# Other places for the steps of softplus, gate and projections in a selective-scan loop, and another prologue

## The diff under test

No stage's computation is altered. The changes are these.

- PE multiplies the tile `ones` by itself into an unused bank at several places of the prologue (`warm`); nobody reads the result. For that the memset of `ones` goes first on DVE.
- The load of x is cut into batch 0 (early) and batches 1 to 3 (behind the loads of the first layer's weights), with a semaphore of its own.
- `taps`, which multiplies the convolution's taps into the projection's weights on POOL, works in halves, and each half of the convolution waits for its own.
- In the prologue ACT does the logarithm of softplus and the copy of its linear part before more of the silu of step 1.
- In the loop `rows` goes ahead of the last but one `sum_y` of the step before, `dt_in` moves from s = 2 to 1, and `z` from s = 0 to 2, behind `dt_in`. ACT's stages move with them: `rows_copy` from s = 1 to 0, `dt_abs` from 3 to 2, `z_copy` from 1 to 4, `norm_log` from 2 to 3, and `conv_exp` and `conv_log` of half 0 one state later. The waits for the shared banks are turned round to fit: `z` waits for `dt_abs`, and the output projection and the convolution wait for `z_copy`.
- `sum_y` stands at s = 5, 7, 8, 11, 12, 14 in place of 5, 6, 8, 10, 12, 14, and behind the convolution of that state.

```diff
@@ -142,7 +142,7 @@
         S = {n: sem(n) for n in (
-            "pre_loaded", "x_loaded", "in_loaded0", "in_loaded1", "w_pre", "w_post", "wload", "rows_stored", "out_done",
+            "pre_loaded", "x_loaded", "x_rest", "in_loaded0", "in_loaded1", "w_pre", "w_post", "wload", "rows_stored", "out_done",
             "chunk0", "chunk1", "chunk2", "chunk3", "chunk4", "chunk5",
@@ -880,7 +880,7 @@
             for dst, src in ((ctx_sb[:, :], ctxT), (pw1[:, :], pre_w1), (pw2[:, :], pre_w2)):
                 sp.dma_start(dst, src).then_inc(S["pre_loaded"], 16)
             for dst, src in ((par[:, :, :], params.rearrange("l p k -> p l k")), (fn[:, :], fnorm),
-                             (h[:, :, PREP:TOK], xT.rearrange("d (b t) -> d b t", b=BATCH))):
+                             (h[:, 0, PREP:TOK], xT[:, 0:SEQ])):
                 sp.dma_start(dst, src).then_inc(S["x_loaded"], 16)
             def load_in(l):
@@ -906,6 +906,7 @@
                 src = x_dram[n % 2:n % 2 + 1, 2 * CHUNK * c:2 * CHUNK * (c + 1), :].broadcast_to([128, 2 * CHUNK, TOK])
                 sp.dma_start(bc[:, g % RING], src).then_inc(S["chunk%d" % (g % RING)], 16)
             load_in(0)
+            sp.dma_start(h[:, 1:, PREP:TOK], xT[:, SEQ:].rearrange("d (b t) -> d b t", b=BATCH - 1)).then_inc(S["x_rest"], 16)
             load_pre(0)
             load_post(0)
             load_in(1)
@@ -983,6 +984,8 @@
             def square(n):
                 act.wait_ge(S["h_ready"], n + 1)
+                if n == 1:
+                    act.wait_ge(S["x_rest"], 16)
                 wait(act, S["ms_ready"], n)
                 A(sq[:, :], h[:, n % BATCH, :], ACT.Square).then_inc(S["sq_ready"], 1)
@@ -1134,11 +1137,11 @@
             dt_poly(0)
             dt_mask(0)
             conv_relu(1, 0)
+            dt_log(0)
             conv_exp(1, 0)
-            dt_log(0)
+            dt_relu(0)
             conv_log(1, 0)
             conv_sigmoid(1, 0)
-            dt_relu(0)
             dt_copy(0)
             da0_of(0, 0)
             da0_of(0, 1)
@@ -1157,16 +1160,18 @@
                                 da0_of(T + 1, ahead - STATES)
                     if s == 0 and head:
                         square(T + 2)
-                    if s == 1 and tail:
+                    if s == 0 and tail:
                         rows_copy(T + 1)
+                    if s == 1 and tail and (T + 1) % BATCH == 0:
+                        diagonal((T + 1) // BATCH)
+                    if s == 2 and tail:
+                        dt_abs(T + 1)
+                    if s == 3 and tail:
+                        dt_exp(T + 1)
+                    if s == 3 and head:
+                        norm_log(T + 2)
+                    if s == 4 and tail:
                         z_copy(T + 1)
-                    if s == 2 and tail and (T + 1) % BATCH == 0:
-                        diagonal((T + 1) // BATCH)
-                    if s == 2 and head:
-                        norm_log(T + 2)
-                    if s == 3 and tail:
-                        dt_abs(T + 1)
-                        dt_exp(T + 1)
                     if s == 4 and head:
                         norm_exp(T + 2)
                     if s == 5 and tail:
@@ -1178,8 +1183,9 @@
                         dt_log(T + 1)
                     if s in (7, 11) and head:
                         conv_relu(T + 2, s // 11)
+                    if s in (8, 11) and head:
                         conv_exp(T + 2, s // 11)
-                    if s in (8, 13) and head:
+                    if s in (9, 13) and head:
                         conv_log(T + 2, s // 13)
                     if s in (9, 13) and head:
                         conv_sigmoid(T + 2, s // 13)
@@ -1203,11 +1209,11 @@
         @block.vector
         def _(V):
+            V.memset(ones[:, :], 1.0 / DIM).then_inc(S["consts"], 1)
             V.memset(hn[:, 0:TAPS - 1], 0.0).then_inc(S["consts"], 1)
             for i, value in enumerate((-SMALL, GUARD, -3.0 ** 0.5 / 4)):
                 V.memset(consts[:, i:i + 1], value).then_inc(S["consts"], 1)
             V.memset(da0[:, :, 0:1], 0.0).then_inc(S["consts"], 1)
-            V.memset(ones[:, :], 1.0 / DIM).then_inc(S["consts"], 1)
             V.memset(xd[XROWS:XROWS + RANK + 1, :], 1.0).then_inc(S["consts"], 1)
             V.wait_ge(S["p_e"], 1)
             V.tensor_scalar(ec[:, 0, 0:256], ec[:, 0, 0:256], BIG, 1.0, ALU.min, ALU.add).then_inc(S["p_w"], 1)
@@ -1383,8 +1389,11 @@
             def taps(l):
                 pool.wait_ge(S["in_loaded%d" % (l % 2)], 32 * (l // 2) + 32)
-                pool.tensor_tensor(wtap[:, l % 2], wtap[:, l % 2], win[:, l % 2, 0:INNER].rearrange("p (o e) -> p o e", o=1)
-                                   .broadcast_to([128, TAPS, INNER]), ALU.mult).then_inc(S["wtap_ready"], 1)
+                for hf in range(HALVES):
+                    cols = slice(hf * 128, (hf + 1) * 128)
+                    pool.tensor_tensor(wtap[:, l % 2, :, cols], wtap[:, l % 2, :, cols],
+                                       win[:, l % 2, cols].rearrange("p (o e) -> p o e", o=1).broadcast_to([128, TAPS, 128]),
+                                       ALU.mult).then_inc(S["wtap_ready"], 1)
             taps(0)
             taps(1)
@@ -1426,8 +1435,15 @@
         @block.tensor
         def _(pe):
             mm = pe.matmul
+
+            def warm(count):
+                for i in range(count):
+                    mm(psum[:, DA1_BANK, 0:128], ones[:, :], ones[:, :], start=True, stop=True)
+            pe.wait_ge(S["consts"], 1)
+            warm(6)
             pe.wait_ge(S["pre_loaded"], 48)
             mm(psum[:, Q_STAGE, 0:256], pw1[:, :], ctx_sb[:, :], start=True, stop=True).then_inc(S["p_mm"], 1)
+            warm(6)
             pe.wait_ge(S["p_s"], 1)
             mm(psum[:, Q_STAGE, 0:256], pw2[:, :], y2[:, 0, 0:256], start=True, stop=True).then_inc(S["p_mm"], 1)
             pe.wait_ge(S["consts"], 7)
@@ -1444,11 +1460,14 @@
             def conv(n, hf, pairs):
                 l, b = n // BATCH, n % BATCH
+                if 0 in pairs and b == 0:
+                    pe.wait_ge(S["wtap_ready"], HALVES * l + hf + 1)
                 if 0 in pairs and hf == 0:
-                    if b == 0:
-                        pe.wait_ge(S["wtap_ready"], l + 1)
                     pe.wait_ge(S["hn_ready"], n + 1)
-                    wait(pe, S["rl_ready"], n)
+                    if n > 1:
+                        pe.wait_ge(S["zc_ready"], n)
+                    else:
+                        wait(pe, S["rl_ready"], n)
                 if 0 in pairs and hf == 1 and n:
                     pe.wait_ge(S["xi_ready"], 2 * n + 1)
                 for p in pairs:
@@ -1474,7 +1493,7 @@
             def z(n):
                 l, lo = n // BATCH, first_col(n)
-                wait(pe, S["u0_ready"], n)
+                wait(pe, S["rl_ready"], n + 1 if n else 0)
                 for hf in range(HALVES):
                     i = mm(bank(z_bank(n) + hf, lo), win[:, l % 2, INNER + hf * 128:INNER + (hf + 1) * 128],
                            hn[:, TAPS - 1 + lo:], start=True, stop=True)
@@ -1482,7 +1501,7 @@
             def dt_in(n):
                 pe.wait_ge(S["row_ready"], n + 1)
-                pe.wait_ge(S["zc_ready"], n + 1)
+                wait(pe, S["u0_ready"], n)
                 for hf in range(HALVES):
                     i = mm(bank(Q_STAGE + hf), wdt[XROWS:XROWS + RANK + 1, hf * 128:(hf + 1) * 128],
                            xd[XROWS:XROWS + RANK + 1, :], start=True, stop=True)
@@ -1512,7 +1531,7 @@
                     pe.wait_ge(S["w_post"], 16 * (T // BATCH) + 16)
                 pe.wait_ge(S["y2_ready"], T + 1)
                 if live(T + 2):
-                    pe.wait_ge(S["rl_ready"], T + 3)
+                    pe.wait_ge(S["zc_ready"], T + 3)
                 elif live(T + 1):
                     pe.wait_ge(S["u0_ready"], T + 2)
                 for hf in range(HALVES):
@@ -1533,35 +1552,40 @@
                 if s == 15:
                     norm_var(pe, 0, 0, R_STAGE)
+            warm(2)
             mean(0)
+            warm(8)
             conv(0, 0, (0, 1))
             conv(0, 1, (0, 1))
             z(0)
             mean(1)
+            warm(6)
             rows(0)
+            warm(2)
             dt_in(0)
             conv(1, 0, (0, 1))
             conv(1, 1, (0, 1))
             for T in range(STEPS):
                 tail, head = live(T + 1), live(T + 2)
                 for s in range(STATES):
+                    if s == 0 and tail:
+                        rows(T + 1)
                     if s in (0, 2) and T:
                         sum_y(T - 1, SPAIRS - 2 + s // 2)
+                    if s == 1 and tail:
+                        dt_in(T + 1)
+                    if s == 2 and head:
+                        mean(T + 2)
+                    if s == 2 and tail:
+                        z(T + 1)
                     if s == 4:
```

(11 more changed lines are left out.)

## The computation

```python
def rmsnorm(x, w): return x * rsqrt(mean(x * x, -1) + 1e-5) * w

def mamba_block(x, ip_w, cw, cb, xp_w, dtp_w, dtp_b, A_log, Dp, op_w):
    xi, z = split(einsum('bsd,ed->bse', x, ip_w), 2, -1)
    xi = silu(causal_depthwise_conv(xi, cw, taps=4) + cb)
    dt, Bm, Cm = split(einsum('bse,fe->bsf', xi, xp_w), [8, 24], -1)
    dt = softplus(einsum('bsr,er->bse', dt, dtp_w) + dtp_b)
    dA = exp(dt[..., None] * -exp(A_log))
    dBu = dt[..., None] * Bm[:, :, None, :] * xi[..., None]
    h[t] = dA[t] * h[t - 1] + dBu[t]          # a scan over 320 tokens
    y = (einsum('bes,bs->be', h[t], C[t]) for every t) + xi * Dp
    return einsum('bse,de->bsd', y * silu(z), op_w)

p = silu(ctx @ pre_w1) @ pre_w2               # 4 x 64 x 96 -> 4 x 64 x 128
h = concatenate([p, x], 1)                    # 4 x 320 x 128, float32
for l in range(4):                            # INNER 256, STATES 16, RANK 8
    h = h + mamba_block(rmsnorm(h, norm_w[l]), ...)
x = rmsnorm(h, final_norm_w)[:, 64:, :]
x = self_attention(layernorm(x)) + x          # 16 heads of 64
x = cross_attention(layernorm(x), ctx) + x
x = geglu(layernorm(x)) + x
```

## The kernel as it stood

| | before |
|---|---|
| time, median of 3 | 937.3 us (937.21 to 937.91) |
| profiled execution: time / span | 934.37 us / 932.6 us |
| DVE busy | 756.4 us, 81% |
| POOL busy | 583.7 us, 63% |
| PE busy | 781.1 us, 84% |
| ACT busy | 640.7 us, 69% |

### One profiled run, no edit

The page is one execution under the profiler, slowest core; times in us unless marked ns, Lnnn a source line. Parts: engine busy times, 40 slices in busy tenths (PEclk is TensorE's granted clock), DMA queues, the critical chain, the costliest instruction groups (busy, mean ns, idle before and its releaser), DMA issues.

```text
span 932.6 us, 10834 instructions
## 1 busy us (share of the span) xinstructions
PE 781.1 (84%) x3124; PEld 503.9 (54%) x3124; DVE 756.4 (81%) x1111; ACT 640.7 (69%) x1408; POOL 583.7 (63%) x302
## 2 busy tenths in 40 slices
PE   5587887877988988889888677587899999989978
PEld 2254554544545545556455455355566665558943
DVE  1388999999899999999999999994887786847723
ACT  4586877878778777877787887663675566635423
POOL 2189999999999999999999889994000000014300
PEclk9689999998989889899899998989999999999989
DMA  3557442632525416335254164300000000000000
GB/s 110 227 204 236 174 171 94 226 136 97 184 79 230 171 57 214 137 110 184 67 207 170 65 225 171 102 1 0 1 1 1 0 0 1 1 1 1 1 0 23
DMA packets 16077, 95.11 MB, mean 102 GB/s; under 512 B 3188, under 2 KB 5592, under 8 KB 7832
## 3 DMA queue, kind: packets, MB, share of 16 engines
q1 hardware_dynamic: 16024, 94.48, 28.1%
HBM read 93.30 MB, written 1.18 MB: 101 GB/s over the span
## 4 chain that ended last, share of the span: by engine, by line
PE 34%; DVE 15%; issue 7%; ACT 4%; POOL 1%; DVEq 0%; ACTq 0%
DVE hs L1228 4%; PE psum L1505 4%; DVE psum L1246 3%; PE psum L723 3%; PE psum L300 3%; PE psum L694 3%; PE psum L716 3%; PE psum L705 3%; PE psum L294 2%; DVE hs L1236 2%; PE psum L867 1%; PE psum L809 1%; PE psum L799 1%; PE psum L789 1%; PE psum L1497 1%
## 5 line engine op out<-in xcount | busy, mean ns | idle before, releaser
L1505 PE MATMUL psum<-hc,ident 128*128 128x320 f32 (+1 forms) x1024 | 316.6, 459 | 80.9 <-POOL hc L1410 80.6
L1410 POOL TENSOR_TENSOR hc<-hs,bc 128x1280 f32<-128x1280 f32 (+1 forms) x128 | 354.1, 2766 | 46.2 <-DVE hs L1236 23.8
L1505 PEld LDWEIGHTS psum<-hc,ident 128*128 128x128 f32 x1024 | 204.0, 204 | 184.8 <-POOL hc L1410 115.6
L1236 DVE TENSOR_TENSOR_SCAN hs<-psum,drive 128x320 f32<-128x320 f32 x256 | 207.1, 809 | 34.3 <-ACT psum L964 33.8
L1398 POOL TENSOR_TENSOR drive<-uu,bc 128x640 f32<-128x640 f32 x128 | 198.1, 1548 | 23.4 <-DVE uu L1284 23.4
L1228 DVE TENSOR_TENSOR_SCAN hs<-drive,psum 128x640 f32<-128x640 f32 x128 | 187.8, 1467 | 0.1
L964 ACT ACTIVATE psum<-dt,nega 128x320 f32<-128x320 f32 x256 | 134.5, 525 | 51.7 <-DVE hs L1236 51.4
L974 ACT ACTIVATE drive<-dt,nega 128x319 f32<-128x319 f32 x256 | 127.9, 548 | 0.0
L408 POOL COPY dt<-hs 128x256 f32<-128x256 f32 (+1 forms) x8 | 3.1, 398 | 182.8 <-DVE hc L377 170.4
L1246 DVE TENSOR_TENSOR psum<-psum,bc 128x640 f32<-128x640 f32 x128 | 103.1, 805 | 0.1
L1456 PE MATMUL psum<-hn,wtap 128*128 128x320 f32 x256 | 81.2, 464 | 12.2 <-DVE xi L1262 8.2
(11 more groups left out here) (151 smaller groups left out, 1139.5 us busy)
## 6 DMA issues: line engine op xcount, KB each, us to landing
bc<-x_scratch SPq DMA_DIRECT2D x64, 1280.0 KB, 6.6
wtap<-w_taps SPq DMA_DIRECT2D x4, 512.0 KB, 6.9
win<-w_in SPq DMA_DIRECT2D x4, 256.0 KB, 6.1
wq<-w_q SPq DMA_DIRECT2D x2, 512.0 KB, 8.9
x_scratch<-xd SPq DMA_DIRECT2D x16, 40.0 KB, 1.5
h<-xT SPq DMA_DIRECT2D x1, 512.0 KB, 4.0
wout<-w_out SPq DMA_DIRECT2D x4, 128.0 KB, 5.9
wk<-w_k SPq DMA_DIRECT2D x1, 512.0 KB, 8.4
```

The lines of the kernel that those rows point to most:

```text
L1236: V.tensor_tensor_scan(hs[:, 1, idx % OUTS, :], bank(DA1_BANK), dbu1[:, s % NBUF, :], 0.0, ALU.mult, ALU.add).then_inc(S["scan1_done"], 1)
L1410: pool.tensor_tensor(hc[:, :, slot_of(T, p), lo:], hs[:, :, slot_of(T, p), lo:], c_s, ALU.mult)\
L1505: i = mm(bank(Y_BANK + hf, lo), ident[:, :], hc[:, hf, slot_of(T, p).start + k, lo:], start=False, stop=p == SPAIRS - 1 and k == PAIR - 1)
```

## Timing with the edit

New time over old: 0.9847, so faster.

| | before | after |
|---|---|---|
| median | 937.3 us (935.2 to 938.12, 5 runs) | 921.05 us (919.15 to 927.71, 5 runs) |
| ratio, 95% interval | | 0.9847, 0.9826 to 0.9867 |
| profiled execution: time / span | 934.37 / 932.6 us | 927.71 / 925.9 us |
| first scan of DVE | 41.05 us | 35.71 us |
| last store of the rows (step 14) | 568.8 us | 559.0 us |

The change makes the kernel 1.5% faster: the medians differ by 16.3 us, and the ratio of 0.9847 makes it 14.3 us. The profiled execution is the slowest of its five; its mean granted clock was 0.927, and 0.934 to 0.936 in the other four. So it shows where the waits are, and their sum may be too large.

What follows compares the result with a forecast made beforehand. DVE was taken to set the loop's pace, with POOL close behind. From 937.3 us, 19 for the loop and 5.5 for the prologue came off, attention unchanged, giving 912.8; likeliest 912 us, range 898 to 929.

Steps and rivals of the forecast that it cites:

- The loop's term: Loop step starts: DVE's wait for ACT's `da1` shrinks by 1.2 to 1.4 of 1.94 us at 15 starts, about 19 us.
- the prologue's term: Prologue: warm matmuls, reordering, half of one `taps` (1.2 us) and earlier load bring the first scan 5 to 6 us earlier.
- The count: Loop: 1.2 to 1.4 of the 1.94 us wait saved at each of 15 step starts, about 19 us.
- little earlier: Loop: DVE's first gate product needs a `sum_y` that comes little earlier, so not all of the 32.6 us can go.
- let it bind once DVE started earlier: Loop: POOL has only 43.3 us idle, part of it hand-over, so its `hc` binds once DVE starts earlier.
- The rival that the kernel gets slower: Loop: `dt_abs` holds `da1`, `z_copy` holds norm and output projection; 0.5 us more per step start, about 942 us; slower: 0.07.

## Looking back

### Why the prediction was right in its range and wrong in the loop

**What the gain is made of.** The kernel became 1.5% faster, 937.3 to 921.05 us. With the new prologue and the old loop it took 928.7 us (ratio 0.9926), and with the old prologue and the new loop 931.1 us (0.9938). So the two halves of the change bring about 7 and 6 us, each within 2 us. In the prologue the main cause is TensorE's clock: the granted clock holds at 2.4 GHz through the rows and the input of softplus (1.24 and 1.34 us, before 2.21 and 2.50), because matmuls of ones fill the waits. In the loop it is the same clock that held the gain to 6 us: it is halved behind a gap of about 2 us in TensorE's work, which the new order left in place, and eight matmuls of ones in that gap brought the changed kernel from 921.05 to 904.9 us. Without the matmuls of ones in the prologue the first scan starts 4.4 us later and the kernel takes 931.8 us.

**The loop's term was the step that failed.** The forecast was about 912 us, with a range of 898 to 929. The direction was right, and 921.05 us lies inside because the range was wide and the prologue's term held, not because the loop did what was said. The forecast said that DVE stood still for 32 us in the loop waiting for ACT's decays, that most of this falls at the start of a step behind the rows and the copy of z, and that 19 us of it would go. Where the wait came from was right: in the trace after, it fell from 32.0 to 6.8 us. But 20.7 us of another wait came in its place, ahead of the first gate product, and DVE's waits fell only from 32.3 to 29.6 us in the profiled executions. The loop's order gave 5.8 us beside the old prologue and 7.6 beside the new one (928.7 to 921.05), a third of the 19. The count was also a little high: the forecast took 1.2 to 1.4 us from each of 15 step starts, and the trace before has 22.0 us of this wait at 13 step starts; the rest of the 32 lies elsewhere in the steps.

**Why the wait only moved.** The gate product needs the last sum over the states of the step before, and PE reaches it at the end of a queue that starts behind a gap. In the old order this queue took 9.3 us from POOL's product, which releases it, and in twelve steps the gate product began 0.03 or 0.04 us after its end; it showed no wait because the late scan hid it. The new order's queue takes 8.9 us from the silu that releases it. The forecast did name this sum as coming "little earlier", but left only 0.5 to 0.7 us of wait in a step for it and all else, where the wait at the gate product alone measured 1.7 to 2.0 us in ten of the twelve steps that had it.

**What the queue was made of.** PE stands idle for about 2 us around its start (2.40 us in the step shown after, 1.94 before), and the granted clock behind the gap is a mix of 1.0 and 0.5: one sum took 4.0 us that takes 2.42 at full clock. Eight useless matmuls in that gap made it 2.42 us, cut the wait ahead of the gate product from 20.7 to 0.8 us, and brought the kernel to 904.9 us. That shows that the clock on PE's path, and not POOL, held the change back. The same stands in the trace of the changed kernel without any filler: in two of its steps the sum took 2.42 us and DVE did not wait at the gate product. The old wait for ACT's decays, which the forecast put down to the order of the stages, followed the clock as well: behind a halved sum it was 1.55 to 2.18 us in ten step starts, and 0.19 and 0.30 us in the two whose sum ran at full clock. The Trainium skill says in "TensorE: Matmul & The Clock Gate", section "What's actually happening", that "the default state is throttled, and activity releases the throttle"; these runs agree, with 4.0 us behind a gap and 2.42 without one.

**POOL was no bound.** The forecast let it bind once DVE started earlier. In the changed kernel POOL still stood idle for 31.7 us ahead of its products from 50 to 600 us, and DVE waited 2.1 us for it. Only with the filler did the wait for POOL become DVE's longest, at 5.1 us.

**The rival that the kernel gets slower** through the new places of softplus and the z copy did not come: after the change DVE waits for the decays 0.5 us at most, in 17 places. But it was near. With the last sum put ahead of the input of softplus, softplus held the decays back, that wait was 29.5 us again and the kernel took 932.1 us.

**The prologue's term** was 5 to 6 us, and the first scan came 5.34 us earlier. Its parts were mis-sized. The convolution of step 1 did not get faster (4.61 us after, 4.20 before), since the clock was at a half again, so the reordered logarithm still waited for it: the lead was 5.15 us ahead of that place and 5.34 behind it. Putting the logarithm ahead of silu's exponential saved 0.6 us there (it begins 0.43 us behind silu's first step, before 1.03), and the slower convolution took 0.4 of them back. The first convolution starts 1.5 us earlier after the change, but only 0.75 without the matmuls of ones (13.13 to 12.38), and then 1.0 us of lead is left at the first scan, less than two executions of one prologue differ by. The matmuls of ones did the rest.

**Still open.** Taking the matmuls of ones out of the prologue cost 10.8 us, and the first scan accounts for 4.4 of them. The other 6 us went with a lower granted clock over the whole run (0.920 to 0.933, otherwise mostly 0.934 to 0.936); what links the two was not found, and the two profiled executions don't show these 6 us in the loop. Of the loop's order, no single move was run by itself. One of them may matter more than the forecast saw: in the old order, where the clock held at the start of a step, a new wait of about 2 us for the decays came 16 us later, behind a convolution that PE did after a sum (10.4 of 25.9 us in the old order with the filler). The new order, which does that convolution first, has no such wait.

### What to carry to other kernels

When a wait is taken off the engine that sets the pace, look at what the next instruction of that engine needs and when it is there: if it begins within a few hundredths of a microsecond of its input, a second wait is hidden under the first, and the gain is the difference of the two and not the first. Look for equal matmul groups with two durations (here 2.42 and 4.0 us): where the slow one stands behind a gap in PE's work and on the path to the engine that sets the pace, filling the gap with useless matmuls can be worth more than reordering. Order and filler have to fit: here the same filler was worth 16 us in the new order and 4 in the old one. There it came too late in five steps, behind an earlier gap, and in most of the others the next wait took over. Look at the steps of one trace one by one: a step in which the clock happened to hold shows what holding it is worth, and which wait comes next.

### What the runs showed of the hardware

- A gap of about 2 us in PE's work (1.94, 2.29 and 2.40 in the steps shown) was enough for a halved clock behind it in many steps and not in all of them: in the kernel without the matmuls of ones in the prologue the sum behind gaps of 2.14 and 2.13 us took 2.42 us, and behind another gap of 2.14 us 3.88. With eight 128 x 128 matmuls of ones (16 passes in 1.95 us) in the gap the granted clock stayed at 1.00.
- The same prologue code met different clocks: from 24 to 32 us the granted clock was 0.50 in one execution and 0.90 in another, and the first scan began at 35.71 and at 33.73 us.
- The Trainium skill, on the same page and in the same section, says that the penalty of the clock's ramp is below 1% of a typical kernel's span. What these runs show of it agrees: without the matmuls of ones the first scan came 4.4 us later, 0.5% of the time, and that covers the gaps of the prologue beside the ramp. The whole kernel took 1.1% longer (0.9956 against 0.9847 of the time before), but nothing shows that the rest is the ramp's.
